# Second layer norm of a two-layer graph network: taking the message mean out in the second stage, and a last pass of add, square and scale

### What does this kernel compute?

```python
def _layernorm(x, axis=-1, eps=1e-05):
    m = jnp.mean(x, axis=axis, keepdims=True)
    v = jnp.var(x, axis=axis, keepdims=True)
    return (x - m) / jnp.sqrt(v + eps)

# layer 0: edge attributes are added to both end nodes, then an MLP
agg = agg.at[src].add(edge_attr).at[dst].add(edge_attr)
h = relu(concat([x, agg], 1) @ W1 + b1) @ W2 + b2
x = _layernorm(x + h)
# layer 1: a message per edge, from node dst to node src, 4 heads of 16
q, k, v = per-head x @ Wq, x @ Wk, x @ Wv
alpha = (q[dst] * k[dst]).sum(-1) / sqrt(16) * edge_weight * edge_weight_n2
msg = alpha[:, :, None] * v[dst]
out = segment_sum(msg, src, N)
x = _layernorm(x + out)
```

### Which lines change?

Before, the last pass takes the mean of `x1 + acc` out of each node row. Now each message has its own mean taken out in the second stage, by two VectorE instructions for the tiles of a step, ahead of the split into bf16 parts. The `x1` rows come out of the first layer norm, which has taken their mean out. In the last pass the two mean instructions are gone, the addition moves from GpSimd to VectorE, and GpSimd only scales. The steps of the last pass's software pipeline are shifted to fit.

```diff
+            def deviate_message(i, off):
...
+                dve.wait_ge(S["msg"], k + 1)
+                nc.vector.tensor_reduce(total_m[:, 0:t], v3(msg[:, 0:t * F]), AX_X, ALU.add).then_inc(S["msg_tot"], 1)
+                dve.wait_ge(S["msg_tot"], k + 1)
+                nc.vector.scalar_tensor_tensor(out=v3(msg[:, 0:t * F]),
+                                               in0=total_m[:, 0:t].unsqueeze(2).to_broadcast([P, t, F]),
+                                               scalar=-1.0 / F, in1=v3(msg[:, 0:t * F]), op0=ALU.mult,
+                                               op1=ALU.add).then_inc(S["msg_dev"], 1)
             def split_message(i, off):
...
-                dve.wait_ge(S["msg"], k + 1)
+                dve.wait_ge(S["msg_dev"], k + 1)
...
                 message(i, off - 2)
+                deviate_message(i, off - 2)
                 sum_squares("n_", i, off - 1)
                 split_message(i, off - 2)
...
 # last pass, VectorE
-            def deviate_last(i, off):
...
-                dve.wait_ge(S["f_add"], f + 1)
-                nc.vector.tensor_reduce(total_l[off % 4][0:n, 0:c], t, AX_X, ALU.add).then_inc(S["f_tot"], 1)
-                dve.wait_ge(S["f_tot"], f + 1)
-                nc.vector.scalar_tensor_tensor(out=t, in0=total_l[off % 4][0:n, 0:c].unsqueeze(2).to_broadcast([n, c, F]),
-                                               scalar=-1.0 / F, in1=t, op0=ALU.mult,
-                                               op1=ALU.add).then_inc(S["f_dev"], 1)
+            def add_last(i, off, kept=False):
...
+                dve.wait_ge(f_in[s], 16 * m if kept else 16 * before + 32 * (m - before))
+                other = held[0:n, bass.ds(f * JL * F, JL * F)] if kept else x1_in[off % 4][0:n, 0:c * F]
+                nc.vector.tensor_tensor(rows_l[s][0:n, 0:c * F], rows_l[s][0:n, 0:c * F], other,
+                                        ALU.add).then_inc(S["f_add"], 1)
...
-            def last_step(i, off):
-                deviate_last(i, off - 1)
-                sum_squares_last(i, off - 2)
-                invert_last(i, off - 3)
+            def last_step(i, off, kept=False):
+                add_last(i, off, kept)
+                sum_squares_last(i, off - 1)
+                invert_last(i, off - 2)
 # last pass, GpSimd: add_last leaves
-            def last_step(i, off, kept=False):
-                add_last(i, off, kept)
-                scale_last(i, off - 4)
...
+            for f in range(CH, CH + 5):
+                scale_last(0, f - 3)
 # last pass, ScalarE
-                act.wait_ge(S["f_dev"], f + 1)
+                act.wait_ge(S["f_add"], f + 1)
...
-                store_last(i, off - 5)
-                square_last(i, off - 1)
-                root_last(i, off - 2)
+                square_last(i, off)
+                root_last(i, off - 1)
+                store_last(i, off - 4)
```

More of the change, by code:

```diff
@@ L199, in build @@
         msg = sb("msg", [P, G * F])
+        total_m = sb("total_m", [P, G])
         rows_l = views(node_rows, 6, JL * F) + views(node_out, 2, JL * F)
         x1_in = views(edge_rows, 4, JL * F)
-        total_l = slots_of(sb, "total_l", [P, JL], slots=4)
         sqsum_l = slots_of(sb, "sqsum_l", [P, JL], slots=4)
@@ L231, in build @@
             "n_tot n_dev n_sq n_sqsum n_std n_rstd n_x1 "
-            "x_turned x_turn_sb zv qk alpha alpha_w msg gidx "
-            "f_add f_tot f_dev f_sq f_sqsum f_std f_rstd f_out").split()}
+            "x_turned x_turn_sb zv qk alpha alpha_w msg msg_tot msg_dev gidx "
+            "f_add f_sq f_sqsum f_std f_rstd f_out").split()}
         attr_in = slots_of(sem, "attr_in")
@@ L496, in _ @@
                 edges_step(0, k)
[L498 to L508, removed]
             def scale_last(i, off):
@@ L518, in scale_last @@
                                         ALU.mult).then_inc(S["f_out"], 1)
-            def last_step(i, off, kept=False):
-                add_last(i, off, kept)
-                scale_last(i, off - 4)
-            pool.wait_ge(S["n_x1"], SB + 1)
             for n in range(8):
-                last_step(0, n, kept=True)
-            with pool.Fori(1, HELD // 16) as i:
+                scale_last(0, n - 3)
+            with pool.Fori(1, CH // 8) as i:
                 for n in range(8):
[L529 to L534, removed]
+                    scale_last(i, n - 3)
+            for f in range(CH, CH + 5):
+                scale_last(0, f - 3)
         @block.scalar
@@ L718, in _ @@
                     last_step(i, n)
-            for f in range(CH, CH + 7):
+            for f in range(CH, CH + 6):
                 last_step(0, f)
@@ L1083, in message @@
                                         ALU.mult).then_inc(S["msg"], 1)
+            def deviate_message(i, off):
+                k = at(i, off)[0]
+                if not exists(k):
+                    return
+                t = tiles(k)
+                dve.wait_ge(S["msg"], k + 1)
[5 more added lines that the diff above has]
+                                               op1=ALU.add).then_inc(S["msg_dev"], 1)
             def split_message(i, off):
@@ L1127, in deviate_last @@
                 n, c = last_size(f)
-                t = v3(rows_l[s][0:n, 0:c * F])
-                dve.wait_ge(S["f_add"], f + 1)
-                nc.vector.tensor_reduce(total_l[off % 4][0:n, 0:c], t, AX_X, ALU.add).then_inc(S["f_tot"], 1)
-                dve.wait_ge(S["f_tot"], f + 1)
-                nc.vector.scalar_tensor_tensor(out=t, in0=total_l[off % 4][0:n, 0:c].unsqueeze(2).to_broadcast([n, c, F]),
-                                               scalar=-1.0 / F, in1=t, op0=ALU.mult,
-                                               op1=ALU.add).then_inc(S["f_dev"], 1)
+                before = HELD // 16
+                m = i + off // 8 + 1
+                dve.wait_ge(f_in[s], 16 * m if kept else 16 * before + 32 * (m - before))
+                other = held[0:n, bass.ds(f * JL * F, JL * F)] if kept else x1_in[off % 4][0:n, 0:c * F]
+                nc.vector.tensor_tensor(rows_l[s][0:n, 0:c * F], rows_l[s][0:n, 0:c * F], other,
+                                        ALU.add).then_inc(S["f_add"], 1)
             def sum_squares_last(i, off):
@@ L1153, in invert_last @@
                 nc.vector.reciprocal(rstd_l[off % 4][0:n, 0:c], std_l[off % 4][0:n, 0:c]).then_inc(S["f_rstd"], 1)
-            def last_step(i, off):
-                deviate_last(i, off - 1)
-                sum_squares_last(i, off - 2)
-                invert_last(i, off - 3)
+            def last_step(i, off, kept=False):
+                add_last(i, off, kept)
+                sum_squares_last(i, off - 1)
+                invert_last(i, off - 2)
             for n in range(8):
-                last_step(0, n)
-            with dve.Fori(1, CH // 8) as i:
+                last_step(0, n, kept=True)
+            with dve.Fori(1, HELD // 16) as i:
+                for n in range(8):
+                    last_step(i, n, kept=True)
+            with dve.Fori(HELD // 16, CH // 8) as i:
                 for n in range(8):
                     last_step(i, n)
-            for f in range(CH, CH + 6):
+            for f in range(CH, CH + 4):
                 last_step(0, f)
```

### What does the profiler show before the change?

The page is one execution under the profiler, slowest core; times in us unless marked ns, Lnnn a source line. Parts: engine busy times, 40 slices in busy tenths (PEclk is TensorE's granted clock), DMA queues, the critical chain, the costliest instruction groups (busy, mean ns, idle before and its releaser), DMA issues. The chain is left out here.

```text
span 3271.2 us, 48803 instructions
## 1 busy us (share of the span) xinstructions
PE 1579.7 (48%) x14858; PEld 1251.4 (38%) x14858; DVE 1830.6 (56%) x5119; ACT 749.9 (23%) x1866; POOL 2533.9 (77%) x1673
## 2 busy tenths in 40 slices
PE   1122243333333333333218888878887888883000
PEld 0122232333333333333216666566665666652000
DVE  1233354444444444444417766777676776675998
ACT  0000000000000000000014444444444444442222
POOL 0255688888888888888876888888888888886998
PEclk9555555555555555555559888888888888886555
DMA  9988865555555556556444555555555555563687
GB/s 208 197 164 162 194 120 107 94 102 106 104 92 108 102 92 119 92 98 112 71 98 120 122 123 122 125 146 141 142 141 145 151 141 143 141 152 84 227 301 258
DMA packets 607214, 446.95 MB, mean 137 GB/s; under 512 B 494722, under 2 KB 514402, under 8 KB 607178
## 3 DMA queue, kind: packets, MB, share of 16 engines
q1 hardware_dynamic: 411304, 343.85, 35.4%
q0 software_dynamic: 187664, 76.94, 23.5%
q10 hardware_dynamic: 8210, 25.75, 1.9%
HBM read 229.34 MB, written 217.04 MB: 136 GB/s over the span
## 5 line engine op out<-in xcount | busy, mean ns | idle before, releaser
L438 POOL DMA_INDIRECT table<-pays,targets x391 | 629.0, 1609 | 301.3 <-DMA table<-zeros 127.4
L438 POOL DMA_INDIRECT acc<-pays,targets x391 | 649.8, 1662 | 135.5 <-issue 123.5
L438 POOL DMA_INDIRECT table<-payd,targetd x391 | 607.5, 1554 | 146.3 <-issue 117.7
L475 POOL DMA_INDIRECT edge_rows<-table,gidx x391 | 397.2, 1016 | 134.6 <-issue 113.1
L748 PE MATMUL pair<-parts,sames 128*128 128x64 bf16 x5856 | 272.0, 216 | 354.0 <-issue 237.7
L748 PEld LDWEIGHTS pair<-parts,sames 128*128 128x128 bf16 x5856 | 247.2, 113 | 401.9 <-issue 390.3
L748 PE MATMUL pair<-parts,samed 128*128 128x64 bf16 x2928 | 172.9, 241 | 433.1 <-DVE samed L930 433.1
L803 PE MATMUL pair<-xaT,w 128*128 128x512 f32 x588 | 364.1, 705 | 0.0
L814 PE MATMUL pair<-w,hT 128*128 128x64 f32 x2350 | 338.8, 294 | 0.0
L814 PEld LDWEIGHTS pair<-w,hT 128*128 128x128 f32 x2350 | 333.0, 218 | 1.6
L748 PEld LDWEIGHTS pair<-parts,samed 128*128 128x128 bf16 x2928 | 157.5, 130 | 448.3 <-DVE samed L930 448.3
(11 more groups left out here) (108 smaller groups left out, 3120.2 us busy)
## 6 DMA issues: line engine op xcount, KB each, us to landing
node_rows<-table SPq DMA_DIRECT2D x97, 768.0 KB
same_kept<-sames SPq DMA_DIRECT2D x97, 320.0 KB, 3.9
sames<-same_kept SPq DMA_DIRECT2D x97, 320.0 KB, 3.2
table<-zeros SPq DMA_DIRECT2D x2, 12672.0 KB, 61.7
table<-zeros SPq DMA_DIRECT2D x24, 1056.0 KB
acc<-zeros SPq DMA_DIRECT2D x22, 1152.0 KB, 6.3
node_out<-in_x SPq DMA_DIRECT2D x97, 256.0 KB, 3.0
table<-node_out SPq DMA_DIRECT2D x97, 256.0 KB, 3.7
```

Source lines behind the costliest of these rows:

```text
L438: nc.gpsimd.indirect_dma_start(dest[:, :], bass.IndirectOffsetOnAxis(ap=target[c][off % 4][:, g:g + 1], axis=0), pay[c][off % 4][:, g * F: ...
L475: nc.gpsimd.indirect_dma_start(xg[off % 4][0:n, g * ROW:(g + 1) * ROW], None, table[:, :], bass.IndirectOffsetOnAxis(ap=gidx[off % 4][0:n, ...
```

### How fast was the old version?

| what | value |
|---|---|
| time, median of 3 (lowest to highest) | 3277.89 us (3276.12 to 3281.12) |
| the profiled execution's own time | 3272.91 us |
| its span | 3271.2 us |
| busy, share of the span | VectorE 56%, GpSimd 77%, TensorE 48%, ScalarE 23% |
| first addition of the last pass | at 3008.92 us |
| last pass, 3120 to 3170 us: VectorE, GpSimd, ScalarE busy | 49.65, 49.81, 13.36 of 50 us |
| one L1130 (row sums) of 128 x 1024 in the last pass, from 3020 us | 1.15 to 1.21 us |
| one L1143 (sums of squares), one L1153 (reciprocal) in the last pass | mean 1189 ns, 234 ns |
| one ScalarE square L688 in the last pass | mean 1004 ns |
| moved by a full step of the last pass | 0.5 MB of `acc`, 0.5 MB of `out`, and from step 16 on 0.5 MB of `x1` |

### What happened to the run time?

New time over old: 0.9838, so faster.

| what | before | after |
|---|---|---|
| time, median of 4 (lowest to highest) | 3279.02 us (3276.12 to 3281.12) | 3225.50 us (3219.23 to 3230.16) |
| ratio to before, 95% interval | | 0.9838 (0.9823 to 0.9853) |
| span of the profiled execution | 3271.2 us | 3217.4 us |
| second stage, first gather to last scatter issued | 1313.1 us | 1320.5 us |
| last pass, first addition to the end of the span | 262.3 us | 204.4 us |

The kernel became 53.5 us faster, 1.6%. The prediction was 3241 us, 3226 to 3261.

A forecast was written before the change was run, and what follows sets the result against it. It took GpSimd to pace the second stage, and VectorE and GpSimd, both full and taking turns, the last pass, whose loaded steps would then meet the transfers. 3277.9 - 30 - 13 - 2 + 8 = 3241 us, 3226 to 3261.

The forecast's parts named there:

- The new mean instructions fit into VectorE's idle time; 5 to 10 us for contention: Second stage: row sum and subtraction, about 0.42 + 0.43 us, fit VectorE's 3.1 us idle a step; stretched GpSimd transfers cost 5 to 10 us.
- Two-operand instructions of VectorE and GpSimd take turns, which makes 2.2 + 1.9 + 1.1 = 5.15 us.: Last pass before: GpSimd's 3.33 us addition holds 1.1 us of VectorE's subtraction plus 2.2 of its own; the scale takes 1.9.
- The 16 held steps go at about 3.3 us and save 30 us.: Last pass, 16 held steps: from 5.15 us a step to about 3.3, saving 30 us.
- The others meet the transfers; 4.75 us a step saves 13 us.: Last pass, the other 33 steps: transfers at about 348 GB/s need 4.5 us for 1.57 MB; 4.75 taken, saving 13 us.
- Fill and drain are a little shorter, 2 us.: Last pass, fill and drain of its pipeline: a little shorter, saving 2 us.
- The strongest way to the other side: Second stage: new VectorE work stalls GpSimd's transfers fully, 83 us against 45 gained, near 3316 us; slower by over 0.2%: 0.06.

### Why was the prediction wrong in size?

The main cause of the 53.5 us is that the mean's two VectorE instructions left the last pass, where the subtraction and GpSimd's addition had held each other up: without it that addition fell from 3.33 to 2.34 us. From its first addition to the end of the execution the last pass fell from 262.3 to 204.4 us. With the mean taken out of the messages and the addition left on GpSimd, the last pass took 218.3 us, so 44.0 of the 57.9 us come without the move of the addition, and the move adds 13.9. Before, VectorE and GpSimd were both busy all the time and took 5.14 us a step that loads the first layer's rows `x1`; after, such a step takes 4.41 us with the transfers busy 0.97 at 352 GB/s, and one that finds these rows on the core 3.08 us on average. With those loads taken out a step fell to 3.33 us at unchanged engine work.

- **"The new mean instructions fit into VectorE's idle time; 5 to 10 us for contention" (8 taken).** It came out so. Put into the kernel before by themselves they cost 8.8 us (ratio 1.0029, 1.0017 to 1.0040). VectorE's wait for gathered rows shrank by 0.72 us a step, most of the 0.85 that they take. A gather on GpSimd grew by 25 ns, 9.6 us over 391, from 1016 to 1028 ns in three kernels without them to 1039 to 1052 in three with them; a scatter did not (1661 to 1664 and 1656 to 1662 ns). But the size of the charge was taken from no row, so that it met is partly luck, and which of the two instructions stretches the gathers was not told apart.
- **"Two-operand instructions of VectorE and GpSimd take turns, which makes 2.2 + 1.9 + 1.1 = 5.15 us."** Right. With the mean gone from the last pass and the addition still on GpSimd, that addition fell from 3.33 to 2.34 us (2.2 in the sum) and the scale stayed at 1.9. The Trainium skill, "SBUF — State Buffer", section "Who interferes with whom", says that a VectorE instruction with two inputs in SBUF contends with a GpSimd instruction that reads SBUF, and its section "Summary: rules for kernel authors" that the second to issue waits until the first finishes; the trace agrees with its 3.33 against 2.34 us. Row sums do not wait: 1.15 to 1.22 us beside GpSimd or not.
- **"The 16 held steps go at about 3.3 us and save 30 us."** These are the steps that find `x1` on the core. Mis-sized a little the other way: they saved 25.2 us. The step itself is faster than forecast, 2.84 us, as the addition stands behind the scale for only 0.46 us of it. But some steps wait for the buffers' reload, and the first steps of the old kernel, which only added, were cheap (4.65 us on average, not 5.15).
- **"The others meet the transfers; 4.75 us a step saves 13 us."** This is the first step that failed. That the transfers would set these steps was right, the size was not: 4.41 us a step, 32 x 0.73 = 23.4 us. The prediction took 348 GB/s as the limit, 303 GB/s divided by its busy share of 0.87, and then added a quarter of a microsecond for imperfect filling. Neither holds: the transfers ran at 352 GB/s with a share of 0.97, and the same last pass, in the kernel without the message mean, ran at 376 GB/s and 4.11 us a step. Nor is a rate all that binds. A load waits for a buffer whose store is issued four steps after its addition, so four steps cannot be shorter than one store, one load and the instructions between: 17.8 us, 4.44 us a step, on the chain that ended last. Whether the rate or this loop through the buffers sets the step stays open, as no run changed the buffers, or the place of the store by itself.
- **"Fill and drain are a little shorter, 2 us."** The second step that failed: from the first half step's addition to the end it was 13.9 us in place of 23.3, 9.4 us less. With the mean gone and the addition still on GpSimd, four steps ahead of the scale, it was 17.3 us, so 6.0 us are the mean's work that no longer follows the last full addition. The other 3.4 us came with the addition on VectorE: the scale follows it sooner, with three full scales and not five behind the last full addition.

Together the last pass gave 25.2 + 23.4 + 9.4 = 58 us where the prediction had 45, and 3241 became 3225.5 us. The shortfall in the held steps hid part of the two misses. The strongest way to the other side, 83 us of stalled gathers and scatters, did not come: it was 8.8.

The change needs its parts together. The mean out of the last pass, with the addition left on GpSimd: 26 us faster by the ratio (0.9920), because GpSimd's addition no longer waits for VectorE. The addition moved with the mean left in: 15.5 us slower, because five VectorE instructions fill 5.2 us a step and late `x1` rows come on top (9.3 us of waits over 32 steps, and the turns that are lost behind them). Both without the cost in the second stage: 59.6 us faster.

### What carries over to other kernels?

Where two engines are full and hold each other up, count what they share as one resource: taking the instruction off one engine sped up the other engine's instruction by 1 us. When such a pass meets its transfers, a measured rate divided by its busy share is no limit (348 GB/s by that sum, 376 measured); look as well at the loop through a buffer, from the issue of its store over the next load to the next store. Count the drain by the work that is left behind the last full addition, and by how many steps the producer runs ahead. Work moved into a stage was almost free there when it went to an engine that waits in each step for the engine that sets the pace.

### What did the runs show of the hardware?

- The turns are not quite whole instructions in the trace: a scale of 1.9 us on GpSimd and an addition of 1.16 us on VectorE, each by itself, make 3.06 us, and the step in which they alternated was 2.84. Consecutive instructions of VectorE alone overlap by 0.07 to 0.08 us in the same trace, so a part of it can lie in how spans are recorded.
- The same addition of 128 x 1024 float32 values took 2.34 us on GpSimd and 1.16 on VectorE when neither waited. The Trainium skill, "GPSIMD Engine Reference", section 3.1, gives GpSimd 1.96 times VectorE's time for twice as long an addition; the 2.0 here agrees.
- Loads and stores together, in rows of 4 KB for each partition, ran at 352 and 353 GB/s with a busy share of 0.97 for 141 us in two kernels, and at 376 GB/s and 1.00 for 131.5 us in a third. Single stretches of 10 us reached 417 and 418 GB/s.
